# All sixteen convolution pairs of the first two groups on TensorE, in a fused linear-recurrence and quantized-FFN layer

### What does this kernel compute?

```python
xn = layernorm(x)                                   # [16, 2048, 1024]
s = recurrent(xn)                                   # decayed causal scores, rank 128
def bit_linear(x, w):                               # int8-like rows, ternary weights
    return einsum('bsd,hd->bsh', act_quant(x), weight_quant(w))
h = bit_linear(xn, w1)                              # 1024 -> 4096
h = silu(depthwise_conv1d(h, conv_w) + conv_b)      # 3 taps along the tokens
g = silu(bit_linear(h, w2))                         # 4096 -> 1024
out = x + s * g
# weight_quant: scale = 1 / mean|w| over the whole matrix, round, clip to -1..1
# act_quant:    scale = 127 / max|x| of each row, round
```

### What does the change do?

For groups 0 and 1 every pair goes through `cv` and PSUM; from group 2 on the split is as before. So GpSimd builds sixteen diagonal sets where it built seven. The nine further sets lie in the memory of the four `yv` buffers, which are first written by `center` of group 2; that waits until the last matmul of group 1 that reads the overlapped diagonals is done. The counters of the semaphores follow the new order.

```diff
+FULL = 2
+DIAG = T_PAIRS + V_PAIRS
+def pe_index(i, n):
+    if i < FULL:
+        return NP * i + n
+    return NP * FULL + len(T_PAIRS) * (i - FULL) + T_PAIRS.index(n)
+def v_index(i, n):
+    return len(V_PAIRS) * (i - FULL) + V_PAIRS.index(n)
+def on_pe(i, n):
+    return i < FULL or n in T_PAIRS
...
-    diag = sbuf("diag", [128, len(T_CHUNKS) * 3, 128], F16)
-    yv = [sbuf("yv%d" % i, [128, 2, GT], F32) for i in range(NYV)]
+    diag = sbuf("diag", [128, HC * 3, 128], F16)
+    yv_at = diag_at + len(T_PAIRS) * 6 * 128 * 2
+    yv = [at("yv%d" % i, [128, 2, GT], F32, yv_at + 8 * GT * i)
+          for i in range(NYV)]
...
         def cv(i, n):
-            if n in V_PAIRS:
+            if not on_pe(i, n):
                 return
-            j = T_PAIRS.index(n)
-            q = len(T_PAIRS) * i + j
+            j = DIAG.index(n)
+            q = pe_index(i, n)
...
             if i == 0:
-                t.wait_ge(S["dg"], j // 2 + 1)
+                t.wait_ge(S["dg"], n + 1)
             if q >= 2:
-                t.wait_ge(S["sil"], 16 * ((q - 2) // len(T_PAIRS))
-                          + T_PAIRS[(q - 2) % len(T_PAIRS)] + 1)
+                pi, pn = pe_pair(q - 2)
+                t.wait_ge(S["sil"], 16 * pi + pn + 1)
...
         def silu(i, n):
-            if n in V_PAIRS:
+            if not on_pe(i, n):
...
         def center(i, n):
-            if q == 0:
-                s.wait_ge(S["w1q"], 1 + W1_ORDER.index(8))
-                s.wait_ge(S["ws2"], 16)
-            if q >= NYV:
+            if q < NYV:
+                over = V_PAIRS[(8 * GT * (q + 1) - 1) // 1536]
+                s.wait_ge(S["pcv"], pe_index(FULL - 1, over) + 1)
+            else:
...
-                if 0 <= u < 16 * NG and u % 16 in V_PAIRS:
+                if 0 <= u < 16 * NG and not on_pe(u // 16, u % 16):
                     center(u // 16, u % 16)
...
-                    for b in range((len(T_PAIRS) + 1) // 2):
-                        for n in T_PAIRS[2 * b:2 * b + 2]:
...
-                        inst.then_inc(S["dg"], 1)
+                    for n in range(NP):
+                        j = DIAG.index(n)
+                        gp.tensor_tensor(
+                            out=diag[:, 6 * j:6 * j + 6, :],
...
+                                op=ALU.mult).then_inc(S["dg"], 1)
```

More of the change, by code:

```diff
@@ L48, with pe_pair, v_pair @@
 T_PAIRS = [n for n in range(NP) if n not in V_PAIRS]
-T_CHUNKS = [2 * n + cc for n in T_PAIRS for cc in range(2)]
+FULL = 2
[4 more added lines that the diff above has]
+    return NP * FULL + len(T_PAIRS) * (i - FULL) + T_PAIRS.index(n)
+def pe_pair(q):
+    if q < NP * FULL:
+        return q // NP, q % NP
+    q -= NP * FULL
+    return FULL + q // len(T_PAIRS), T_PAIRS[q % len(T_PAIRS)]
+def v_index(i, n):
+    return len(V_PAIRS) * (i - FULL) + V_PAIRS.index(n)
+def v_pair(q):
+    return FULL + q // len(V_PAIRS), V_PAIRS[q % len(V_PAIRS)]
+def on_pe(i, n):
+    return i < FULL or n in T_PAIRS
 W1_ORDER = [0, 1, 15] + list(range(2, 15))
@@ L116, in build_nc @@
     diag_at = top
-    diag = sbuf("diag", [128, len(T_CHUNKS) * 3, 128], F16)
-    yv = [sbuf("yv%d" % i, [128, 2, GT], F32) for i in range(NYV)]
-    top += 8192 * 3 - (top - diag_at)
+    diag = sbuf("diag", [128, HC * 3, 128], F16)
+    yv_at = diag_at + len(T_PAIRS) * 6 * 128 * 2
+    yv = [at("yv%d" % i, [128, 2, GT], F32, yv_at + 8 * GT * i)
+          for i in range(NYV)]
     w2q_at = top
@@ L662, in conv_v @@
         def conv_v(i, n, cc):
-            q = len(V_PAIRS) * i + V_PAIRS.index(n)
+            q = v_index(i, n)
             c = 2 * n + cc
@@ L918, in silu @@
                 return
-            q = len(T_PAIRS) * i + T_PAIRS.index(n)
+            q = pe_index(i, n)
             s.wait_ge(S["pcv"], q + 1)
@@ L928, in center @@
         def center(i, n):
-            q = len(V_PAIRS) * i + V_PAIRS.index(n)
+            q = v_index(i, n)
             s.wait_ge(S["hev"], 16 * i + n + 1)
-            if q == 0:
-                s.wait_ge(S["w1q"], 1 + W1_ORDER.index(8))
-                s.wait_ge(S["ws2"], 16)
-            if q >= NYV:
-                s.wait_ge(S["sil"], 16 * ((q - NYV) // len(V_PAIRS))
-                          + V_PAIRS[(q - NYV) % len(V_PAIRS)] + 1)
+            if q < NYV:
+                over = V_PAIRS[(8 * GT * (q + 1) - 1) // 1536]
+                s.wait_ge(S["pcv"], pe_index(FULL - 1, over) + 1)
+            else:
+                pi, pn = v_pair(q - NYV)
+                s.wait_ge(S["sil"], 16 * pi + pn + 1)
             for cc in range(2):
@@ L1114, in gpsimd_program @@
                     gp.wait_ge(S["ws2"], 7)
-                    for b in range((len(T_PAIRS) + 1) // 2):
-                        for n in T_PAIRS[2 * b:2 * b + 2]:
[L1117 to L1123, removed]
-                        inst.then_inc(S["dg"], 1)
+                    for n in range(NP):
+                        j = DIAG.index(n)
+                        gp.tensor_tensor(
+                            out=diag[:, 6 * j:6 * j + 6, :],
+                            in0=eyef.ap().unsqueeze(1).broadcast_to([128, 6, 128]),
+                            in1=convw[:, 6 * n:6 * n + 6].unsqueeze(2
+                                ).broadcast_to([128, 6, 128]),
+                            op=ALU.mult).then_inc(S["dg"], 1)
                 if 1 <= p <= NG and m % 2 == 1:
```

### Where does the old version spend its time?

How to read it: one execution, slowest core, us unless ns; L and a number is a source line. 1 busy time by engine, 2 the same in 40 slices (tenths; PEclk the granted TensorE clock), 3 DMA queues, 4 the chain that set the end, 5 groups by cost and what they waited for, 6 DMA issues and landing times.

```text
span 1251.7 us, 24548 instructions; the slowest of 8 cores (1239.8 to 1251.7 us)
## 1 busy us (share of the span) xinstructions
PE 1088.5 (87%) x7802; PEld 751.0 (60%) x7802; DVE 1000.8 (80%) x1806; ACT 798.5 (64%) x1273; POOL 129.4 (10%) x380
## 2 busy tenths in 40 slices
PE   0126667489999999999999999999999999999887
PEld 0014455367667767767667676776767766766433
DVE  2766457788888888888989898989898988878873
ACT  1349979868575767576766666675758575545730
POOL 0100402020201011020201010202020200000000
PEclk9998788789999999999999999999999999999999
DMA  8747824501021111011111201110201001010112
GB/s 239 257 171 237 276 98 164 202 18 39 31 68 35 69 35 69 35 69 35 48 56 35 69 35 69 34 69 34 68 23 50 32 35 35 35 35 35 67 44 74
DMA packets 23453, 97.90 MB, mean 78 GB/s; under 512 B 2848, under 2 KB 5536, under 8 KB 17952
## 3 DMA queue, kind: packets, MB, share of 16 engines
q1 hardware_dynamic: 23328, 96.35, 22.5%
HBM read 79.56 MB, written 16.78 MB: 77 GB/s over the span
## 4 chain that ended last, share of the span: by engine, by line
PE 75%; DVE 7%; DMA 6%; issue 5%; ACT 5%; SPq 1%; DVEq 0%; POOL 0%; ACTq 0%; POOLq 0%
PE psE L382 16%; PE psF L382 16%; PE psB L343 16%; PE psA L343 15%; DMA sb_raw<-w2r 3%; PE psC L368 3%; PE psD L368 3%; DMA sb_raw<-w1r 2%; ACT sb_raw L855 1%; DVE sb_yv L673 1%; PE psG L431 1%; DVE sb_h L724 1%; PE psG L328 1%; SPq L244 1%; PE psH L328 1%
## 5 line engine op out<-in xcount | busy, mean ns | idle before, releaser
L382 PE MATMUL psE<-sb_w2q,sb_h 128*128 128x512 fp8e4 x1024 | 388.0, 379 | 10.4 <-ACT sb_g L977 6.3
L382 PE MATMUL psF<-sb_w2q,sb_h 128*128 128x512 fp8e4 x1024 | 388.0, 379 | 0.0
L343 PE MATMUL psA<-sb_xqT,sb_w1q 128*128 128x256 bf16 x2048 | 255.2, 280 | 19.6 <-DVE sb_w1q L548 15.8
L343 PE MATMUL psB<-sb_xqT,sb_w1q 128*128 128x256 bf16 x2048 | 252.7, 278 | 19.9 <-DVE sb_w1q L548 11.2
L343 PEld LDWEIGHTS psA<-sb_xqT,sb_w1q 128*128 128x128 fp8e4 x2048 | 204.6, 100 | 72.3 <-issue 21.5
L343 PEld LDWEIGHTS psB<-sb_xqT,sb_w1q 128*128 128x128 fp8e4 x2048 | 203.4, 100 | 72.6 <-issue 22.9
L382 PEld LDWEIGHTS psE<-sb_w2q,sb_h 128*128 128x128 f16 x1024 | 100.1, 98 | 112.6 <-issue 15.5
L677 DVE SCALAR_TENSOR_TENSOR sb_yv<-sb_h,sb_convw,sb_yv 128x256 f32<-128x256 f16 x288 | 139.5, 484 | 30.4 <-DVE sb_yv L673 0.5
L724 DVE TENSOR_TENSOR sb_h<-sb_h,sb_rb 128x1024 int16<-128x1024 f16 x128 | 156.4, 1222 | 7.8 <-ACT sb_rb L855 3.0
L382 PEld LDWEIGHTS psF<-sb_w2q,sb_h 128*128 128x128 f16 x1024 | 100.1, 98 | 98.5
L855 ACT ACTIVATE sb_yv<-sb_h,sb_convb,sb_convw 128x256 f32<-128x256 f16 x288 | 155.5, 589 | 0.1
(11 more groups left out here) (133 smaller groups left out, 1224.3 us busy)
## 6 DMA issues: line engine op xcount, KB each, us to landing
sb_raw<-w2r SPq DMA_DIRECT2D x26, 1024.0 KB, 6.9
sb_xin<-x SPq DMA_DIRECT2D x16, 1024.0 KB, 5.0
sb_raw<-w1r SPq DMA_DIRECT2D x16, 1024.0 KB, 16.2
sb_xres<-x SPq DMA_DIRECT2D x32, 512.0 KB, 4.1
out<-sb_g SPq DMA_DIRECT2D x32, 512.0 KB, 2.9
sb_basis_f<-basis SPq DMA_DIRECT2D x1, 512.0 KB, 8.5
sb_basisT_f<-basisT SPq DMA_DIRECT2D x1, 512.0 KB, 8.4
sb_coef_f<-qc SPq DMA_DIRECT2D x1, 128.0 KB, 3.1
```

What stands on the lines that cost most here:

```text
L343: mm = t.matmul(out=psAB[m % 2][:, cc * 256:(cc + 1) * 256], lhsT=w1q[:, 2 * m + cc, dk, :], rhs=xqT[p % 2][:, dk, :], start=(dk == 0), st ...
L382: mm = t.matmul(out=bank[:, 0:512], lhsT=ring[i % 3][:, c, 2 + tl * 128: 130 + tl * 128], rhs=w2q[:, c, o:o + 512], start=(c == 0), stop=( ...
```

### How fast was the old version?

| | before |
|---|---|
| time, median of 3 runs | 1252.8 us (1252.0 to 1261.07) |
| profiled execution, slowest core's span | 1251.7 us |
| spans of the eight cores | 1239.8 to 1251.7 us |
| PE (TensorE) busy | 1088.5 us, 87% |
| DVE (VectorE) busy | 1000.8 us, 80% |
| ACT (ScalarE) busy | 798.5 us, 64% |
| POOL (GpSimd) busy | 129.4 us, 10% |
| chain that ended last | PE 75%, DVE 7%, DMA 6%, issue 5%, ACT 5% |

### What was predicted before the run?

ScalarE was taken as nearest its limit up to about 270 us, TensorE as the limit after; 1252.8 - 8.5 (ScalarE's relief) + 4 (TensorE's added matmuls) = about 1248 us, 8 times in 10 between 1239 and 1256.

### Faster or slower?

The kernel now needs 1.1% less time.

The kernel took 1240.55 us (median of 4 runs, 1240.0 to 1240.85) against 1253.46 us of the kernel before beside it. The ratio is 0.9891, with a 95% interval of 0.9859 to 0.9924: about 13 us, or 1.1%, faster. The profiled execution has a span of 1238.5 us on its slowest core.

The account below looks back on a forecast made before the run.

Parts of the forecast that it names:

- Where the limits lie: Whole run: up to about 270 us ScalarE is nearest its limit (busy 37.3 of 40 us); from there TensorE sets the time.
- ScalarE's relief: Ahead of 270 us: 0.87 us saved a pair, about 12 us of ScalarE, two thirds to three quarters gained, 8 to 9 us.
- VectorE's relief: Groups 0 and 1: VectorE loses about 35 us of passes, part of which the chain of waits crosses; no separate gain.
- TensorE's cost in group 1: Group 1's pairs from step 40 on: six pairs at 0.66 us of added matmuls cost 4 us where TensorE is the limit.
- The diagonals: GpSimd's nine further sets, 1.75 us each, end about 16 us later, roughly when the first convolution starts, and cost little.
- The strongest way to slower: Ramp: TensorE at lower clock, 1.29 us a pair, in lockstep with ScalarE and VectorE; no gain, 4 us cost stays, 1258 us.

### Why was the prediction right on the side and the place, and too small in size?

**Main cause.** The change made the kernel 1.1% faster (1240.55 against 1253.46 us, ratio 0.9859 to 0.9924) because it took 9.4 us of work off ScalarE and 21.7 us off VectorE in the stretch between the first convolution and the second product (the ramp), while the weights are still being scaled and clipped. That stretch fell from 102.5 to 88.8 us in the mean of the eight cores. With ScalarE's load alone put back it was 96.7 us, with VectorE's alone 93.9 us, and with both 103.6 us, at 1256.23 us for the whole: the gain is gone though TensorE still does the convolution.

**Where the limits lie: right.** The prediction split the run at about 270 us, with ScalarE nearest to its limit ahead of that and TensorE the limit behind. The trace after shows the gain in the first part only.

**ScalarE's relief: right in kind, the amount too large.** The forecast was 12 us removed, of which two thirds to three quarters, 8 to 9 us, would be gained. Ahead of the second product ScalarE lost 26 centre taps and 12 SiLUs from `yv` and got 26 SiLUs from PSUM, and its busy time fell by 9.4 us: 7.2 us by group 0 and only some 2 us by group 1, for which the forecast counted 4 to 5. Putting 10.4 us back cost 7.9 us, 0.76 for one. The guessed share was thus close (0.86 for one with VectorE's load there too), and by 0.76 the 9.4 us are worth 7.1 us. The Trainium skill, "Perfetto Trace Analysis", section "Identifying the Most-Contended Engine", says to improve the engine with the highest occupancy first. The ramp agrees so far: ScalarE, busy 88.1 of 102.5 us, has the higher price, 0.76 us for each microsecond put back on it, but relief of the next engine counted too.

**VectorE's relief: the step that failed.** The prediction noted 35 us of removed passes, "part of which the chain of waits crosses", and gave them no term of their own. Put back alone they cost 5.1 us in the ramp and 1.4 us behind it. The two single costs in the ramp add up to 13.0 us, nearly all of its 13.7; the forecast of 8.5 us was ScalarE's part alone. The chain of before already showed it: over the ramp VectorE's passes on the convolution buffers (5.4% for one of the two lines), its evictions (5.3%) and its clipping of w2 (4.0%) stand in it beside ScalarE's centre taps (5.9%). An engine busy 74% of a stretch was on the path at many of its steps.

**TensorE's cost in group 1: about right by itself, but partly hidden.** Six pairs of 0.66 us were to cost 4 us behind the ramp. Between the kernel with only group 0 moved and the one with both groups, that stretch grew by 3.7 us (979.9 to 983.6). Pair 5's matmuls still come just ahead of the second product, so five pairs (3.3 us) lie behind it, and the growth is 3.3 us up to the first product of group 4. Against the kernel before it grew by 1.5 us only, since moving group 0 had first made it 2.3 us shorter, which the prediction did not have. The traces show two parts of these 2.3 us.

The first is the clock where the second product begins. On three of the eight cores of before TensorE has the full clock in the last ten microseconds of the ramp but is idle for 5.0 of them, and then the clock is at the lower of its two levels (0.50, 1.2 GHz) for some three microseconds; on the other five it had been at that level within those ten microseconds and was back at full clock by the start. The three take 1.3 us more from there to the end (983.0 against 981.6 us), half a microsecond in the mean. With only group 0 moved, and with the change, all eight cores have the full clock there. The first five microseconds of core 0 of before, then of core 4 of after; columns: length, busy of PE, PEld, DVE, ACT, POOL, clock, DMA share, GB/s:

```profile
267.30:272.30 5.00, 4.99 (x23) 2.70 (x24) 4.79 (x8) 2.67 (x4) 4.00 (x7) 0.66 0.01 2
```

```profile
254.90:259.90 5.00, 5.00 (x37) 3.44 (x38) 4.89 (x9) 1.69 (x3) 3.75 (x7) 1.00 0.02 3
```

The second is small gaps of TensorE in later phases; 200 us of before (core 6) and of after (core 4), equally far into the stretch:

```profile
470.50:670.50 200.00, 199.56 (x1483) 139.84 (x1482) 174.90 (x333) 132.40 (x227) 24.52 (x79) 1.00 0.14 49
```

```profile
454.90:654.90 200.00, 200.00 (x1481) 139.88 (x1480) 174.97 (x332) 134.04 (x229) 26.14 (x77) 1.00 0.14 49
```

From the first product of group 4 to that of group 15, where all kernels do the same work, before takes 723.0 us, the kernel with only group 0 moved 721.9, the change 721.8, the change with the load put back on ScalarE 721.8 and with the load put back on VectorE 722.4 (means of eight cores; the cores of one kernel differ by 0.2 at most). So VectorE's load in the ramp, and not ScalarE's, is behind about half of this difference, although the extra work is long done: there the traces show TensorE waiting for VectorE's tile `am` 0.7 us in before and 0.6 us with VectorE's load put back, and not at all with the change or with ScalarE's load put back. How the delay lasts through eleven phases, with VectorE 87% busy, is not shown. Some 0.7 of the 2.3 us remains without a cause.

With VectorE's load put back the whole stretch grew by 1.4 us. Most of that is the clock again: five of its eight cores have 0.66 in the first five microseconds and take 985.7 us, the other three 983.6 to 984.0.

**The diagonals: right.** Sixteen sets took GpSimd 26.8 us instead of 12.0 us for seven; the last one starts at about 157 us and the first convolution runs at 163 us. The time from the first product to the first convolution went from 74.4 to 74.9 us.

**The strongest way to slower: did not come.** It was that TensorE at the lower clock, in lockstep with the SiLUs, would eat the ramp's gain. With the change the ramp became 13.7 us shorter. With as many matmuls added to the kernel before, into an unused bank, the ramp was 101.4 instead of 102.5 us and the whole did not move (ratio 0.9988 to 1.0055): TensorE's idle time in the ramp took them in at no cost that the whole shows. The granted clock rose a little with them, from 0.83 to 0.86.

**The sum.** The forecast was 1252.8 - 8.5 + 4 = 1248 us. In the traces' means it was 1246.2 + 0.6 (start) - 13.7 (ramp) + 1.5 (behind) = 1234.6 us. The ramp's gain was 5 us too small in the forecast, by the missing term for VectorE, and the cost behind it 2.5 us too large; both errors point the same way, so nothing cancelled. The measured 1240.55 us lies inside the range of 1239 to 1256 us only near its fast end: the gain was more than twice the forecast 5 us, and faster by over 1% had been given a chance of 0.17. The kernel with only the first group moved took 1241.27 us (ratio 0.9907, 0.9881 to 0.9933), the same within its interval: the second group's pairs gain 4.2 us in the ramp and pay 3.7 us behind it.

### What carries over to other kernels?

In a stretch where several engines take turns and none is quite full, give each of them its own term: here one microsecond put back on the fullest engine (86% busy) cost 0.76 us, and one put back on the next (74% busy) still cost 0.23 us, on more than twice the work. To measure such a price, put the load back as instructions that nothing waits for; if both loads together bring the old time back, as 103.6 against 102.5 us here, little is left for a third cause. And count what moved work costs where its new engine is the limit: of the second group's nine pairs five crossed into TensorE's full stretch, and the nine together gained 4.2 us and cost 3.7. To move only the four that come ahead of it was not tried.

### What did the runs show of the hardware that was not expected?

- The granted clock of TensorE in the ramp went from 0.83 to 0.90 with the change, but only to 0.86 with the same number of extra matmuls and the old waits, for 1.1 us: adding matmuls was not a way to buy time here. With the change and both loads given back it was 0.86 too.
- With the extra matmuls all eight cores had a granted clock of 0.66 to 0.69 in the first five microseconds of the second product, where before three had, and the stretch behind the ramp took 983.0 instead of 982.2 us. On all of them TensorE had been idle for 4.3 of the ten microseconds ahead. The Trainium skill, "TensorE: Matmul & The Clock Gate", section "HAM oscillation — how this bites in real kernels", tells of the clock falling back when TensorE waits for data; here too it fell behind waits, on three cores of before after 5.0 idle microseconds of ten. Such a start cost 1.3 to 2 us on each core that had it.
- VectorE's pass with a scalar and two tensors took 481 ns for 256 elements with 16-bit inputs and a 16-bit output, and 478 to 484 ns with fp32 sums: the narrower types saved nothing.
- ScalarE's activation of 64 elements took 427 ns and that of 256 elements 588 ns, so a quarter of the width took 73% of the time.
